# Routed expert tiles: the next rows turned ahead of the activations, and two register reads taken apart

## The chip, the cores and the metric

The kernel runs on one core of a Trainium2 chip. Its metric is the device time of one execution in microseconds; of several executions the median is taken.

## The reference

A gated cross-attention block is followed by a gated mixture of experts. The input x has 16 batches of 256 tokens with 512 features, 4096 tokens in all. The change touches only the last part:

```python
def _moe_forward(hidden_states, gate_w, expert_gate, expert_up, expert_down, shared_gate, shared_up, shared_down):
    x = hidden_states.reshape(-1, hdim)
    probs = jax.nn.softmax(x @ gate_w.T, axis=-1)
    routing_weights, selected = jax.lax.top_k(probs, TOP_K)                      # TOP_K = 2 of E = 8
    routing_weights = routing_weights / (routing_weights.sum(axis=-1, keepdims=True) + 1e-20)
    combine = jnp.sum(jax.nn.one_hot(selected, E) * routing_weights[..., None], axis=1)
    out = jax.nn.silu(x @ shared_gate.T) * (x @ shared_up.T) @ shared_down.T     # 704 wide
    g = jnp.einsum('nh,eih->nei', x, expert_gate)                                # 352 wide, per expert
    u = jnp.einsum('nh,eih->nei', x, expert_up)
    y = jnp.einsum('nei,ehi->neh', jax.nn.silu(g) * u, expert_down)
    return out + jnp.einsum('neh,ne->nh', y, combine)
x = x + tanh(g_xattn) * xattn(layernorm(x), ctx)      # first part
x = x + tanh(g_ffn) * _moe_forward(layernorm(x), ...) # second part
```

## The kernel before

The program has three stages, one after the other: the attention scores, the mixing with the output projection and the router's logits, and the feed-forward stage (`ffn_stage`). The last has two phases. In the first the shared expert runs over all batches, while the routing is computed and the experts' weights are split. In the second, which is the one changed, the 8192 pairs of a token and its expert are sorted by expert into **71 tiles** of 128 rows (NJ = 71, partly padded). It starts near 784 us.

Every float32 operand of TensorE is used as a sum of a high and a low part. ScalarE copies a value to a rounded format (the high part), and VectorE then computes the rest (the low part); the products are made with both and added up in PSUM. So every operand made on the chip passes ScalarE and then VectorE before TensorE can use it.

One routed tile j goes through these steps:

- **fetch** (GpSimd, line 1405): an indirect DMA gathers the tile's 128 rows of 512 values from DRAM into `xg`, a part of the tile `pair`, of which there are two.
- **turn_x** (TensorE, line 1465): four transposes of `xg` into the PSUM tile `x_ps`. There is one `x_ps`. **xe_high** (ScalarE, line 1158) and **xe_low** (VectorE, line 1349) make from it the two halves of `xt`, of which there are two.
- **up_routed** (TensorE, line 1509): 16 matmuls of `xt` with the expert's gate and up weights, which lie in the ring, into `mm_ps`. It begins only when xe_low of its tile is done.
- **silu_routed** (ScalarE, line 1148) and **h_routed** (VectorE, line 1339) make the activations `h`.
- **turn_h** (TensorE, line 1486): three transposes of `h` into `h_ps`; **ht_high** (ScalarE, line 1153) and **ht_low** (VectorE, line 1344) make the halves of `ht_split`.
- **down_routed** (TensorE, line 1524): 6 matmuls of `ht_split` with the down weights into `mm_ps`.
- **y_of** (ScalarE, line 1165) scales the result by the routing weight into `y_out`, another part of `pair`, of which there are two. It waits until the scatter of two tiles before has landed.
- **scatter** (GpSimd, line 1415): an indirect DMA adds the 128 rows to the output in DRAM. It waits for its own y and until the scatter of the tile before has landed, since two scatters may touch the same rows.

GpSimd's order is written out: fetch(i), then scatter(i-4), then fetch(i+1), and so on, so that between scatter(j-1) and scatter(j) stands fetch(j+4). Fetch(j) also waits until turn_x(j-2) has read the buffer.

TensorE's order is also written out, one round for each j:

```
up(j+1), read two registers for tile j+2, turn_h(j), turn_x(j+2), down(j-1)
```

The two registers are the ring buffer that holds the expert of the tile (line 1490), used as an offset by up and down, and the count that the semaphore `ex_loaded` must reach before up may start (line 1495). Both are read from the tile `experts` in SBUF by TensorE's sequencer, which also issues TensorE's instructions, in program order. ScalarE's order in a round is silu(j+1), ht_high(j), xe_high(j+2), y(j-1); VectorE's is h(j+1), ht_low(j), xe_low(j+2).

The ring has room for four experts. SyncE loads the weights of experts 2 to 7 in turn, each as soon as its buffer is free, in six pieces (line 1094) and a smaller last one (line 1097), and waits for each piece to land before it issues the next. These six loads run beside the tiles.

## Time and profile before

| | |
|---|---|
| median of 3 runs | 1238.09 us (1235.0 to 1242.79) |
| the profiled execution | 1241.13 us, its span 1239.2 us |
| mean granted TensorE clock of the profiled execution | 0.942 of full speed |
| PE busy (matmul) | 1081.4 us, 87% of the span |
| PEld busy (weight load) | 956.2 us, 77% |
| DVE busy | 611.9 us, 49% |
| ACT busy | 500.9 us, 40% |
| POOL busy | 575.0 us, 46% |
| L1509 up_routed, PE | 203.0 us busy in 1136 matmuls, idle before 21.1 us |
| L1524 down_routed, PE | 116.3 us busy in 426 matmuls |
| L1486 turn_h, PE | 36.8 us busy in 213 transposes, idle before 39.1 us |
| L1465 turn_x, PE | 43.2 us busy in 284 transposes (window from 780 us) |
| L1415 scatter, POOL | 113.0 us busy in 71 issues, idle before 236.6 us |

The span of the profile runs from the first to the last instruction, and the execution's own time lies 1.9 us above it. A matmul's length in the trace is longer than the time after which the next can start, so TensorE's idle time is read from the gaps, not from the busy share. PE is the matrix unit, PEld its weight loads, POOL is GpSimd, SPq is SyncE's queue.

### The profile page before, as it was taken

How to read it: one execution, taken by the hardware profiler on the slowest of the kernel's cores; microseconds unless marked ns; L12 is line 12 of the kernel's file. 1: busy time of each engine (PE TensorE's matmuls, PEld its weight loads, DVE VectorE, ACT ScalarE, POOL GpSimd, SP SyncE). 2: the span in 40 equal slices, each digit the busy share in tenths (PEclk: the TensorE clock that was granted, in tenths of full speed). 3: DMA queues.
4: the chain of work that ended last, by engine and by line, in shares of the span. 5: the costliest groups of instructions: out<-in, count | busy, mean ns of one | idle time of the engine just before them, and what ended most of it. 6: DMA issues, size and time to landing. Idle time of an engine off the chain costs nothing.

```text
span 1239.2 us, 21252 instructions
## 1 busy us (share of the span) xinstructions
PE 1081.4 (87%) x6586; PEld 956.2 (77%) x6586; DVE 611.9 (49%) x1170; ACT 500.9 (40%) x953; POOL 575.0 (46%) x531
## 2 busy tenths in 40 slices
PE   6999996999999996999889898888888888888883
PEld 5999985898988885889878787766776776677772
DVE  7766655776777775665444444322222322233221
ACT  3444444555455553434334333233333333333331
POOL 7898844666566650077730000144444443444442
PEclk7999998888899878999999898999999999999997
DMA  9988848676566646366777777588776867454543
GB/s 363 328 300 300 307 150 314 236 267 221 199 210 218 220 170 224 132 185 206 233 255 250 267 234 246 161 204 201 186 174 141 197 144 191 88 90 85 97 86 43
DMA packets 102956, 251.58 MB, mean 203 GB/s; under 512 B 13632, under 2 KB 22336, under 8 KB 102112
## 3 DMA queue, kind: packets, MB, share of 16 engines
q1 hardware_dynamic: 73568, 178.24, 42.5%
q0 software_dynamic: 24704, 63.93, 23.0%
q10 hardware_dynamic: 4608, 8.39, 1.8%
q8 instruction: 49, 0.80, 0.3%
q14 instruction: 27, 0.22, 0.1%
HBM read 146.30 MB, written 104.21 MB: 202 GB/s over the span
## 4 chain that ended last, share of the span: by engine, by line
PE 43%; DMA 17%; DVE 10%; issue 8%; ACT 4%; SPq 2%; POOL 1%; DVEq 0%; ACTq 0%; POOLq 0%
PE mm_ps L1509 13%; PE mm_ps L1524 7%; PE mm_ps L1438 6%; PE y_ps L903 5%; DMA out_dram<-pair,slots 4%; DMA c_in<-ctx_dram 3%; DMA expert_s<-halves 3%; DMA expert_s<-ht_split 3%; PE mm_ps L1450 3%; PE h_ps L1486 2%; PE x_ps L1465 2%; DMA pair<-xn_s,slots 2%; DMA out_dram<-acc 2%; PE u_ps L861 2%; PE o_ps L876 2%
## 5 line engine op out<-in xcount | busy, mean ns | idle before, releaser
L1415 POOL DMA_INDIRECT out_dram<-pair,slots x71 | 113.0, 1592 | 236.6 <-ACT pair L1165 160.9
L1509 PEld LDWEIGHTS mm_ps<-ring,xt 128*128 128x128 f32 x1136 | 182.9, 189 | 51.1 <-issue 50.9
L1509 PE MATMUL mm_ps<-ring,xt 128*128 x1136 | 203.0, 331 | 21.1 <-DVE xt L1349 18.9
L1438 PEld LDWEIGHTS mm_ps<-xt,ring 128*128 128x128 f32 x1408 | 185.2, 197 | 44.7 <-issue 37.3
L1438 PE MATMUL mm_ps<-xt,ring 128*128 128x256 f32 x1408 | 188.7, 288 | 33.3 <-DVE h L1294 24.4
L1339 DVE SCALAR_TENSOR_TENSOR h<-silu,mm_ps 128x352 f32<-128x352 f32 x71 | 37.0, 521 | 259.8 <-ACT silu L1148 259.8
L1405 POOL DMA_INDIRECT pair<-xn_s,slots x71 | 70.6, 995 | 174.8 <-issue 148.5
L1524 PE MATMUL mm_ps<-ring,ht_split 128*128 (+1 forms) x426 | 116.3, 408 | 0.0
L1148 ACT ACTIVATE silu<-mm_ps 128x352 f32<-128x352 f32 x71 | 33.0, 464 | 176.1 <-PE mm_ps L1509 176.1
L1450 PE MATMUL mm_ps<-ring,a_split 128*128 128x512 f32 x352 | 100.8, 406 | 3.3 <-DVE a_split L1304 3.3
L903 PE MATMUL y_ps<-ring 128*128 128x512 f32 x384 | 95.9, 407 | 7.5 <-DVE ring L780 7.5
L451 PE MATMUL w_ps<-ring 128*128 128x512 f32 x384 | 97.3, 403 | 2.3 <-ACT w_out L260 2.1
L836 POOL TENSOR_TENSOR w_out<-w_out,affine 128x512 f32<-128x512 f32 x32 | 41.2, 1287 | 115.4 <-ACT w_out L669 115.4
L903 PEld LDWEIGHTS y_ps<-ring 128*128 128x128 f32 x384 | 73.8, 196 | 25.2 <-DVE ring L780 9.7
L1524 PEld LDWEIGHTS mm_ps<-ring,ht_split 128*128 128x128 f32 (+1 forms) x426 | 75.0, 189 | 12.8 <-issue 0.4
L451 PEld LDWEIGHTS w_ps<-ring 128*128 128x128 f32 x384 | 71.0, 192 | 17.3 <-ACT w_out L260 2.6
L1389 POOL DMA_INDIRECT table_s<-put_rec,put_at x64 | 66.1, 1033 | 27.4 <-issue 14.6
L1165 ACT ACTIVATE pair<-mm_ps,slots 128x512 f32<-128x512 f32 x71 | 48.9, 689 | 60.1 <-PE mm_ps L1524 55.7
L1486 PE MATMUL h_ps<-ident,h 128*128 128x128 f32 x213 | 36.8, 282 | 39.1 <-issue 39.1
L1450 PEld LDWEIGHTS mm_ps<-ring,a_split 128*128 128x128 f32 x352 | 61.9, 196 | 11.1 <-DVE a_split L1304 3.7
L1486 PEld LDWEIGHTS h_ps<-ident,h 128*128 128x128 f32 x213 | 22.2, 140 | 57.2 <-issue 57.1
L861 PE MATMUL u_ps<-ring 128*128 128x256 f32 x384 | 60.1, 323 | 4.1 <-issue 2.7
(178 smaller groups left out, 1891.8 us busy)
## 6 DMA issues: line engine op xcount, KB each, us to landing
ring<-expert_s SPq DMA_DIRECT2D x36, 640.0 KB, 5.4
x_in<-x_dram SPq DMA_DIRECT2D x32, 512.0 KB, 6.1
xt_s<-xt_split SPq DMA_DIRECT2D x32, 512.0 KB, 2.6
xt<-xt_s SPq DMA_DIRECT2D x32, 512.0 KB, 6.5
ring<-shared_s SPq DMA_DIRECT2D x4, 2112.0 KB, 9.9
pair<-gu_dram SPq DMA_DIRECT2D x24, 352.0 KB, 4.3
ct_in<-ctx_t_dram SPq DMA_DIRECT2D x16, 512.0 KB, 6.4
c_in<-ctx_dram SPq DMA_DIRECT2D x16, 512.0 KB, 6.7
```

Source lines behind the costliest of these rows:

```text
L451: mm = pe.matmul(w_ps[:, :], a[:, k, q, c, :], w[:, c, :], start=(c == 0 and n == 0), stop=(c == KC - 1 and n == 2))
L861: mm = pe.matmul(u_ps[:, i, (h % 2) * S:(h % 2 + 1) * S], c[:, k, kt, h * HD:(h + 1) * HD], a[:, h, kt, :], start=(n == 0), stop=(n == 5))
L903: mm = pe.matmul(y_ps[:, q, :], a[:, q, c, :], w[:, c, :], start=(c == 0 and n == 0), stop=(c == KC - 1 and n == 2))
L1165: act.activation(y_out[:, k, :], y_routed(k), ACT.Identity, scale=slots[:, j, 1:2].bitcast(F32)).then_inc(y_ready, 1)
L1389: pool.indirect_dma_start(io["table_cells"], bass.IndirectOffsetOnAxis(ap=put_at[:, k, r, q:q + 1], axis=0), put_rec[:, k, r, q, :], None) ...
L1405: pool.indirect_dma_start(xg[:, k, :], None, io["xn_rows"], bass.IndirectOffsetOnAxis(ap=slots[:, j, 0:1], axis=0)).then_inc(xg_loaded[k], 16)
L1415: pool.indirect_dma_start(io["out_rows"], bass.IndirectOffsetOnAxis(ap=slots[:, j, 0:1], axis=0), y_out[:, k, :], None, compute_op=ALU.add ...
L1438: mm = pe.matmul(gu_shared(k, side), ring[:, at:at + P], xt[:, b % 2, :, p, c * P:(c + 1) * P], start=(c == 0 and p == 0), stop=(c == KC - ...
L1450: mm = pe.matmul(y_shared(b, q), a_split[:, n % 4, p, q * P:(q + 1) * P], ring[:, at:at + DIM], start=(r == 0 and p == 0), stop=(r == SR))
L1486: mm = pe.transpose(h_ps[:, c * P:(c + 1) * P], h[:, k, c * P:(c + 1) * P], ident[:, :])
L1509: mm = pe.matmul(gu_routed(k, side), xt[:, k, 0, p, c * P:(c + 1) * P], ring[:, bass.ds(r * EXW + at, INT)], start=(c == 0 and p == 0), st ...
L1524: mm = pe.matmul(y_routed(k), ht[0:rows, k, p, c * P:(c + 1) * P], ring[0:rows, bass.ds(r * EXW + part_start(p, KC + c), DIM)], start=(c = ...
```

## The change

In each round TensorE, ScalarE and VectorE handle the rows of tile j+2 (turn_x, xe_high, xe_low) ahead of the activations of tile j (turn_h, ht_high, ht_low). On TensorE the two register reads of a tile no longer stand together: the buffer's stands behind up(j+1), the needed count's behind turn_h(j).

```diff
@@ ScalarE
-                ht_high_of(j, k)
                 if j + 2 < NJ:
                     xe_high_of(j + 2, k)
+                ht_high_of(j, k)
@@ VectorE
-                ht_low_of(j, k)
                 if j + 2 < NJ:
                     xe_low_of(j + 2, k)
+                ht_low_of(j, k)
@@ TensorE
-            held = {}
-
-            def look_up(j):
-                held[j] = buffer(j), pe.value_load(experts[0:1, 2, j:j + 1], min_val=16, max_val=16 + 16 * PIECES * (E - 2))
+            held, needed = {}, {}
+
+            def look_up_buffer(j):
+                held[j] = buffer(j)
+
+            def look_up_needed(j):
+                needed[j] = pe.value_load(experts[0:1, 2, j:j + 1], min_val=16, max_val=16 + 16 * PIECES * (E - 2))
...
-                r, needed = held[j]
+                r = held[j]
...
-                wait_alone(pe, ex_loaded, needed, passed)
+                wait_alone(pe, ex_loaded, needed.pop(j), passed)
...
-            look_up(0)
-            look_up(1)
+            for j in range(2):
+                look_up_buffer(j)
+                look_up_needed(j)
...
                 if j + 2 < NJ:
-                    look_up(j + 2)
+                    look_up_buffer(j + 2)
+                    turn_x(j + 2, k)
                 turn_h(j, k)
                 if j + 2 < NJ:
-                    turn_x(j + 2, k)
+                    look_up_needed(j + 2)
                 if j >= 1:
                     down_routed(j - 1, 1 - k)
```

On TensorE, in the middle of a round before the change, between the last matmul of up(j+1) and the first of down(j-1) (TENSOR_LOAD with its two ISA is one register read; "waits" names the semaphores):

```order
L1509 MATMUL mm_ps<-ring,xt 128x352
L1490 TENSOR_LOAD experts
L1490 ISA x2
L1495 TENSOR_LOAD experts
L1495 ISA x2
L1486 MATMUL h_ps<-ident,h 128x128 [waits ht_low,h_ready]
L1486 MATMUL h_ps<-ident,h 128x128 x2
L1465 MATMUL x_ps<-ident,pair 128x128 [waits xe_low,xg_loaded0]
L1465 MATMUL x_ps<-ident,pair 128x128 x3
L1524 ISA [waits acc_ready,ht_low]
```

The same place on TensorE after the change (its lines behind the reads are numbered 3 higher, so that the second read is line 1498 and up's matmuls are line 1512):

```order
L1512 MATMUL mm_ps<-ring,xt 128x352
L1490 TENSOR_LOAD experts
L1490 ISA x2
L1465 MATMUL x_ps<-ident,pair 128x128 [waits xe_low,xg_loaded0]
L1465 MATMUL x_ps<-ident,pair 128x128 x3
L1486 MATMUL h_ps<-ident,h 128x128 [waits ht_low,h_ready]
L1486 MATMUL h_ps<-ident,h 128x128 x2
L1498 TENSOR_LOAD experts
L1498 ISA x2
```

One read and the four transposes of the rows have moved ahead of the three transposes of the activations, and one read now stands between these and down.

ScalarE in one round before:

```order
L1148 ACTIVATE silu<-mm_ps 128x352 [waits h_ready,gu_made]
L1153 ACTIVATE ht_split<-h_ps 128x384 [waits down_made,ht_made]
L1158 ACTIVATE xt<-x_ps 128x512 [waits gu_made,xe_made]
L1165 ACTIVATE pair<-mm_ps,slots 128x512 [waits scattered1,down_made]
```

and after:

```order
L1148 ACTIVATE silu<-mm_ps 128x352 [waits h_ready,gu_made]
L1158 ACTIVATE xt<-x_ps 128x512 [waits gu_made,xe_made]
L1153 ACTIVATE ht_split<-h_ps 128x384 [waits down_made,ht_made]
L1165 ACTIVATE pair<-mm_ps,slots 128x512 [waits scattered1,down_made]
```

The rows' high part now comes first of the two; y, with its wait for the scatter, stays last. GpSimd's and SyncE's orders are unchanged.

## Rows read from the trace of the kernel before

**Rows 1.** Busy time by engine (columns: window, its length, engines, PEclk, DMA).

```profile
804.26:1213.77 409.51, 349.81 (x1945) 289.54 (x1944) 117.65 (x201) 147.25 (x268) 172.55 (x133) 1.00 0.65 143
```

**Rows 2.** Timeline of one round: start us, length us, engine, work [idle before <-releaser].

```profile
950.82 1.59 POOL L1415 DMA_INDIRECT out_dram<-pair,slots  x1 [3.18 <-ACT pair L1165]
...
952.71 1.00 POOL L1405 DMA_INDIRECT pair<-xn_s,slots  x1 [0.30 <-issue]
...
952.92 0.52 PE L1486 MATMUL h_ps<-ident,h 128*128 128x128 f32 x3 [0.64 <-issue]
953.17 0.47 PEld L1465 LDWEIGHTS x_ps<-ident,pair 128*128 128x128 f32 x4
...
953.63 1.65 PE L1524 MATMUL mm_ps<-ring,ht_split 128*128 x6
953.91 0.60 ACT L1158 ACTIVATE xt<-x_ps 128x512 fp32r<-128x512 f32 x1
...
954.54 0.69 DVE L1349 SCALAR_TENSOR_TENSOR xt<-xt,x_ps 128x512 fp32r<-128x512 f32 x1
955.32 0.69 ACT L1165 ACTIVATE pair<-mm_ps,slots 128x512 f32<-128x512 f32 x1 [0.81 <-PE mm_ps L1524]
...
955.52 1.71 PE L1509 MATMUL mm_ps<-ring,xt 128*128 x9 [0.24 <-DVE xt L1349]
956.88 1.61 POOL L1415 DMA_INDIRECT out_dram<-pair,slots  x1 [3.16 <-ACT pair L1165]
```

**Rows 3.** Line 1490 in 950 to 960 us: the first register read, ns min/median/max.

```profile
L1490 PEldq TENSOR_LOAD <-experts x2: 298/304/310, 951.5 to 957.5; - x2
```

**Rows 4.** Line 1495 in 950 to 960 us: the second register read.

```profile
L1495 PEldq TENSOR_LOAD <-experts x2: 297/298/298, 952.2 to 958.2; - x2
```

**Rows 5.** Timeline at the end, where no register is read between the stages.

```profile
1215.14 0.49 PE L1486 MATMUL h_ps<-ident,h 128*128 128x128 f32 x3
```

**Rows 6.** Waits, 790 to 1225 us: who waited for whom, us in total, times, longest.

```profile
POOL out_dram L1415 <- ACT pair L1165: 160.9, 49, 7.9
POOL out_dram L1415 <- DMA out_dram<-pair,slots: 59.0, 18, 6.0
...
PEld x_ps L1465 <- DMA pair<-xn_s,slots: 6.4, 9, 1.5
```

**Rows 7.** Timeline of GpSimd, two scatters in a stretch without weight loads.

```profile
1063.85 1.59 POOL L1415 DMA_INDIRECT out_dram<-pair,slots  x1 [2.83 <-DMA out_dram<-pair,slots]
...
1069.60 1.59 POOL L1415 DMA_INDIRECT out_dram<-pair,slots  x1 [2.86 <-DMA out_dram<-pair,slots]
```

**Rows 8.** Timeline of GpSimd, the last two scatters.

```profile
1224.75 1.55 POOL L1415 DMA_INDIRECT out_dram<-pair,slots  x1 [3.89 <-ACT pair L1165]
1230.26 1.55 POOL L1415 DMA_INDIRECT out_dram<-pair,slots  x1 [3.96 <-DMA out_dram<-pair,slots]
```

**Rows 9.** Scatters, line 1415, in a stretch with weight loads: issue to landing.

```profile
DMA to landing us min/median/max: 4.8/4.9/5.0
```

**Rows 10.** Gathers, line 1405, in the same stretch.

```profile
DMA to landing us min/median/max: 6.0/6.2/6.7
```

**Rows 11.** Gathers, line 1405, in 1052 to 1208 us, without weight loads.

```profile
DMA to landing us min/median/max: 3.9/4.2/5.8
```

**Rows 12.** Timeline of SyncE's queue: the six pieces of each expert's weights.

```profile
788.11 21.01 SPq L1094 DMA_DIRECT2D ring<-expert_s  x6
...
819.13 26.90 SPq L1094 DMA_DIRECT2D ring<-expert_s  x6
...
857.48 29.32 SPq L1094 DMA_DIRECT2D ring<-expert_s  x6
...
906.41 29.73 SPq L1094 DMA_DIRECT2D ring<-expert_s  x6
...
961.37 29.38 SPq L1094 DMA_DIRECT2D ring<-expert_s  x6
...
1015.89 26.07 SPq L1094 DMA_DIRECT2D ring<-expert_s  x6
```

More of the change, by code:

```diff
@@ L1514, in down_routed @@
             def down_routed(j, k):
-                r, _ = held.pop(j)
+                r = held.pop(j)
                 pe.wait_ge(ht_low, j + 1)
```

## The prediction

> **What bounds the kernel now.** I read the busy times of the routed phase first, then one round in the timeline, then the waits. In the 409.5 us from the first routed scatter on, TensorE is the busiest engine, at a granted clock of 1.00, the 2.4 GHz level, throughout [rows 1]; the clock plays no part. The 133 GpSimd instructions there are 67 scatters and 66 gathers, so a round takes 409.5/67 = 6.11 us on average, and the undisturbed one 956.88 - 950.82 = 6.06 [rows 2].
>
> In that round TensorE stands still twice. Before turn_h it is idle for 0.64 us with nothing outstanding ("issue"). That is the register reads: the first starts at 951.5 [rows 3], the second at 952.2 [rows 4], turn_h at 952.92. So one read holds the sequencer for about 0.65 to 0.7 us. The first runs while matmuls that were issued earlier are still being worked off; the second is bare. Near the end, where no register is read, turn_h follows up without a gap [rows 5]. Before up TensorE is idle for 0.24 us on VectorE's xe_low: turn_x ends behind turn_h, then xe_high takes 0.60 and xe_low 0.69 [rows 2].
>
> TensorE is not the only circle of about six microseconds. Two others run through GpSimd, and the reader should see how near they are.
>
> - **The scatter's circle.** A scatter waits for the landing of the one before. In 18 of the rounds it is this landing, not y, that releases it [rows 6]. Where that is so, scatters are 1069.60 - 1063.85 = 5.75 us apart [rows 7], and in the tail, without gathers between, 5.51 [rows 8]. Landing alone is 4.9 us [rows 9].
> - **The gather's circle.** scatter(j-1) frees GpSimd, fetch(j+4) starts 1.89 us after it began, its rows land, turn_x(j+4) runs, and behind that in TensorE's order down(j+1), then y(j+1), then scatter(j+1): two rounds. From turn_x's first weight load (953.17) to the scatter is 3.71 us [rows 2]. Beside the loads of expert weights a gather lands after 6.2 us [rows 10], without them after 4.2 [rows 11]. So this circle asks (1.89 + 6.2 + 3.71)/2 = 5.90 us a round beside loads and 4.90 without. Beside loads it is 0.16 below TensorE's round, and late gathers already show [rows 6].
>
> **The change part by part.**
>
> *One read ahead of turn_x instead of two.* The one that stays starts at about 951.5, as before, and is over at 952.2, when up's last matmul is also through. The 0.64 us go; I take all of it.
>
> *Rows first.* turn_x no longer stands behind turn_h, so xe_high and xe_low start earlier by three transposes (seven take 953.63 - 952.92 = 0.71, so three 0.30), and xe_high no longer stands behind ht_high on ScalarE. xe_low ends about 2 us after turn_x begins; TensorE has turn_x, turn_h and down to do meanwhile, some 2.3 us. The 0.24 us wait goes. The activations' halves come later by about 0.6, but ht_low(j) is used only by down(j), a round later; nothing waits.
>
> *The second read, now between turn_h and down.* The trace shows no read at this place. It costs 0 at least, if the seven transposes, once issued, cover it as up's matmuls cover the first; 0.64 at most, bare as the second read is now. The transposes last 0.71 but need a little of that to be issued, and down's own wait and offset come after the read; I take 0.25, near the covered end, since rows 3 show a read that is covered.
>
> TensorE's own round is then 6.06 - 0.64 - 0.24 + 0.25 = 5.43. It stops being the bound: the scatter's circle is at 5.75. What is late next is the landing of a scatter, and behind it ScalarE in y, which waits for the scatter of two tiles before and holds silu and both high parts; TensorE then runs a round ahead and stops at xe_low. That is a shift of the wait, not another cost.
>
> *The gather's circle gets longer.* Three transposes (0.30) and what shows of the read (0.25) now lie between turn_x and down: 3.71 becomes 4.26. Beside loads it asks (1.89 + 6.2 + 4.26)/2 = 6.18 us a round, more than the 6.06 of now; without them 5.18, less than the scatter's 5.75.
>
> **The sum.** Six expert loads run [rows 12]. Six pieces span 162.4 us in total as five intervals and one issue; with the landing of the sixth and the smaller seventh I take 7/5 of it, 227 us, of which 16 lie before the first scatter: 211 us, or 34.5 rounds of 6.11. The other 32.5 rounds have no load beside them.
>
> - Without loads: 6.06 to 5.75 is 0.31 a round. Of the 18 rounds that already go at the scatter's pace I give half to these; 23.5 rounds x 0.31 = -7.3 us.
> - Beside loads: 34.5 x (6.18 - 6.11) = +2.4. Each of the five stretches entered from a free one begins with 2 x (5.75 - 5.18) = 1.1 us in hand, -5.7. Against that, disturbed rounds: now they cost 67 x 0.05 = 3.4 us on average because the circles behind TensorE catch up afterwards; with no such reserve I add as much again, +3.4. Together 0.
> - The two rounds before the first scatter: -0.7.
>
> Together -8.0 us. The profiled execution took 1241.1, so 1233.1; the median of the runs lies 3.0 below it, so **1230**.
>
> Bounds: the read at 0 gives 34.5 x 0.12 = 4 us less, at 0.64 34.5 x 0.2 = 7 more; gathers at 6.0 instead of 6.2 give 3.5 less, at 6.7, the longest of the stretch, 9 more.
>
> **The rivals.**
>
> 1. *The gather does not bind* (0.18). Its landing shortens, since it now meets other traffic, and the rounds beside loads also go at the scatter's pace: 25.5 of them gain 0.31, another -8, in all 1222. For it: outside the loads it lands after 4.2. Against: the order of scatter and gather on GpSimd does not change.
> 2. *TensorE's gain shows in full* (0.03). A round of 5.43 plus 0.05 of disturbance: 67 x 0.63 = -42 us, 1196. It needs a scatter that lands and is followed in under 5.4. Against: rows 7 and 8. The page "DMA: Bandwidth & Descriptors" of the Trainium skill, section "Anatomy of one DMA — SWDGE (gpsimd) path", gives a GpSimd transfer as about 2.0 us plus its bytes at 436 GB/s, an estimate of 2.6 us for the 256 KB of a tile; by that rule the scatter could not be the bound and this rival would be the result. The trace differs, with 4.9 us for the accumulating scatter [rows 9], and the measurement decides.
> 3. *Slower: the lengthened gather circle takes more than the rest gives* (0.09). The mechanism is the one above, its place is turn_x behind a late gather beside the loads. At 6.7 us a round is (1.89 + 6.7 + 4.26)/2 = 6.43: 34.5 x 0.32 = +11, the reserve on entry is gone, disturbances +3.4, against -8.0: 1244. It outweighs the gain from a landing of about 6.5 us on, or from 6.2 us on if in addition the read is bare.
> 4. *The read is only moved, not hidden* (0.10). 0.64 comes back before down. TensorE's round is 5.82, so the free rounds gain 0.24 (-5.6), and the gather's circle is 6.38 beside loads, +7 over the forecast there: about 1239. Against: rows 3.
>
> **How the numbers follow.** The forecast has 0.60. The range is 1219 to 1241: rival 1 with some room below, rival 4 and the upper bound of the read above; outside remain rival 2 and most of rival 3. Runs of this kernel tell about 1% (12 us) from no change. Faster by more than that, below 1225.7, takes rival 2, most of rival 1 and the lower edge of the forecast: 0.26. Slower by more than that, above 1250.5, takes the hard end of rival 3: 0.04. Within 1%: 0.70.
>
> **What would show it.** In the timeline of a free stretch: no issue gap before turn_x, a gap of about 0.25 before down, up starting without a wait on xe_low where nothing is late; scatters 5.7 to 5.8 us apart, released by a DMA in most rounds instead of 18; y waiting for a scatter. Beside loads: turn_x waiting for the gathered rows in most rounds, scatters about 6.1 apart. A round of 5.4 anywhere would refute the scatter's circle; rounds of 5.75 beside loads with a gather still at 6.2 would refute the gather's; a gap of 0.6 before down would refute the covered read.

## The result, and where the time went

The changed kernel is not faster but slower: 1249.4 us (1237.3 to 1253.8, 7 runs) against 1237.0 (1232.6 to 1242.8, 7 runs) for the kernel before on the same chip, a ratio of 1.009 with the interval 1.0047 to 1.0133. The forecast was 1230, its range ended at 1241. The profiled execution of the changed kernel took 1248.8 us, that of the kernel before 1241.1, so this pair differs by 7.7 us. In short, TensorE's round became shorter as forecast, but beside the loads of expert weights the gathered rows then come late, and y and the scatter behind them with them.

The chain of work that ended last has changed hands, as foreseen. In the changed kernel's page it reads (shares by engine, then by line):

```profile
DMA 35%; PE 18%; DVE 11%; issue 9%; ACT 5%; SPq 2%; POOL 2%; DVEq 0%; POOLq 0%; ACTq 0%
DMA out_dram<-pair,slots 17%; DMA pair<-xn_s,slots 7%; PE mm_ps L1438 4%; PE y_ps L903 4%; DMA expert_s<-ht_split 3%; PE mm_ps L1527 3%; DMA out_dram<-acc 3%; DMA expert_s<-halves 3%; DMA c_in<-ctx_dram 2%; POOL out_dram L1415 2%; PE mm_ps L1450 2%; DVE xt_split L787 2%; DVE acc L1315 1%; DVE o_stats L727 1%; DVE x_xn L745 1%
```

Before, TensorE held 43% of the chain and DMAs 17%:

```profile
PE 43%; DMA 17%; DVE 10%; issue 8%; ACT 4%; SPq 2%; POOL 1%; DVEq 0%; ACTq 0%; POOLq 0%
```

TensorE is no longer the bound of the routed phase. The busy times of the changed kernel over the same 67 rounds, from the first scatter to the 68th, answer to [rows 1] (columns as there):

```profile
802.50:1221.70 419.20, 361.23 (x1950) 311.58 (x1949) 112.11 (x201) 143.02 (x268) 172.57 (x134) 0.95 0.62 140
```

The phase takes 419.2 us instead of 409.5, and the granted clock, 1.00 throughout before, is 0.95 on average. The waits of 790 to 1235 us answer to [rows 6] (who waited for whom, us in total, times, longest):

```profile
POOL out_dram L1415 <- DMA out_dram<-pair,slots: 142.8, 49, 5.8
POOL out_dram L1415 <- ACT pair L1165: 86.4, 18, 7.6
...
PEld x_ps L1465 <- DMA pair<-xn_s,slots: 68.9, 49, 4.2
...
PEld mm_ps L1527 <- issue: 15.9, 53, 0.9
...
PE mm_ps L1512 <- DVE xt L1349: 1.3, 1, 1.3
```

The wait of up for xe_low, the last row, was this in the kernel before:

```profile
PE mm_ps L1509 <- DVE xt L1349: 18.9, 69, 1.6
```

Four of these are what the forecast said. The scatter is now released by the landing of the one before in 49 rounds instead of 18. Up waits for xe_low once instead of in every round. The second register read shows as an issue gap before down in most rounds. And turn_x waits for its gathered rows in 49 rounds instead of 9, 68.9 us instead of 6.4, which is more than the 34.5 rounds beside loads for which it was forecast. In the row of the scatters that y releases lies the miss: there are only 18, but GpSimd waits 4.8 us in each on average, where it was 3.3 (160.9 us in 49 rounds, [rows 6]). The longest wait says nothing here: the 7.6 us, and the 7.9 before, are those of the first scatter of the phase. One sign of the forecast is missing too: y waiting for a scatter, of which there are two cases, both at the very end.

**A free stretch**, without weight loads beside it. The timeline of the changed kernel, which answers to [rows 2] (start us, length us, engine, work, idle before and its releaser):

```profile
1091.25 1.59 POOL L1415 DMA_INDIRECT out_dram<-pair,slots  x1 [2.57 <-DMA out_dram<-pair,slots]
...
1091.86 0.66 PE L1465 MATMUL x_ps<-ident,pair 128*128 128x128 f32 x4 [0.45 <-DMA pair<-xn_s,slots]
...
1092.35 0.49 PE L1486 MATMUL h_ps<-ident,h 128*128 128x128 f32 x3
...
1092.89 1.67 PE L1527 MATMUL mm_ps<-ring,ht_split 128*128 x6
...
1093.18 0.69 DVE L1349 SCALAR_TENSOR_TENSOR xt<-xt,x_ps 128x512 fp32r<-128x512 f32 x1 [0.72 <-ACT xt L1158]
...
1094.40 2.73 PE L1512 MATMUL mm_ps<-ring,xt 128*128 x16
...
1096.68 1.59 POOL L1415 DMA_INDIRECT out_dram<-pair,slots  x1 [2.54 <-DMA out_dram<-pair,slots]
...
1102.06 1.59 POOL L1415 DMA_INDIRECT out_dram<-pair,slots  x1 [2.48 <-DMA out_dram<-pair,slots]
```

The scatters stand 5.43 and 5.38 us apart. Turn_x and turn_h follow each other, the read shows as 0.28 before down, and xe_low is over at 1093.87, before up begins at 1094.40. This is the picture that was forecast, a little faster than its 5.75. The forecast had also said that a round of 5.4 anywhere would refute the scatter's circle, and here is one of 5.38. The rows show what that sign had left out: the scatter still waits for the landing of the one before, and that landing came earlier. The 40 rounds whose middle lies outside the loads have a median of 5.56 us; their mean, with the disturbed ones, is 5.75. Before, 35 such rounds had a mean of 5.97 and a median of 5.97.

**A stretch beside the loads.** GpSimd's timeline, and turn_x of the same time:

```profile
939.65 1.59 POOL L1415 DMA_INDIRECT out_dram<-pair,slots  x1 [6.48 <-ACT pair L1165]
941.55 0.99 POOL L1405 DMA_INDIRECT pair<-xn_s,slots  x1 [0.30 <-issue]
946.19 1.59 POOL L1415 DMA_INDIRECT out_dram<-pair,slots  x1 [3.64 <-DMA out_dram<-pair,slots]
948.08 1.00 POOL L1405 DMA_INDIRECT pair<-xn_s,slots  x1 [0.30 <-issue]
951.89 1.59 POOL L1415 DMA_INDIRECT out_dram<-pair,slots  x1 [2.81 <-DMA out_dram<-pair,slots]
953.79 0.99 POOL L1405 DMA_INDIRECT pair<-xn_s,slots  x1 [0.30 <-issue]
960.12 1.59 POOL L1415 DMA_INDIRECT out_dram<-pair,slots  x1 [5.34 <-ACT pair L1165]
...
965.58 1.59 POOL L1415 DMA_INDIRECT out_dram<-pair,slots  x1 [2.56 <-DMA out_dram<-pair,slots]
```

```profile
954.31 0.67 PE L1465 MATMUL x_ps<-ident,pair 128*128 128x128 f32 x4 [2.15 <-DMA pair<-xn_s,slots]
...
954.80 0.82 PE L1486 MATMUL h_ps<-ident,h 128*128 128x128 f32 x3
...
955.75 2.78 PE L1527 MATMUL mm_ps<-ring,ht_split 128*128 x6
...
958.57 0.69 ACT L1165 ACTIVATE pair<-mm_ps,slots 128x512 f32<-128x512 f32 x1 [2.42 <-PE mm_ps L1527]
...
960.92 0.60 PE L1465 MATMUL x_ps<-ident,pair 128*128 128x128 f32 x4
```

Follow one turn of the gather's circle. The scatter starts at 946.19, the fetch behind it at 948.08, turn_x of its rows at 954.31, 6.2 us after the fetch, and the scatter two rounds on at 960.12. That is 13.93 us for two rounds, where the forecast had 1.89 + 6.2 + 4.26 = 12.35. The first two terms are met to a few hundredths. The third, from turn_x to the scatter, is 5.81 instead of 4.26, and the reason stands mostly in the row of down: six matmuls take 2.78 us, where they took 1.65 [rows 2]. The windows of these microseconds show why (the number behind POOL's is the granted clock):

```profile
948.00:951.40 3.40, 3.40 (x19) 3.14 (x20) 1.15 (x2) 1.30 (x3) 1.00 (x1) 1.00 0.89 150
951.40:954.80 3.40, 1.25 (x9) 0.96 (x8) 0.52 (x1) 0.46 (x1) 2.59 (x2) 1.00 0.62 154
954.80:958.20 3.40, 3.26 (x11) 2.39 (x10) 1.15 (x2) 1.09 (x2) 0.00 (x0) 0.50 0.58 129
```

TensorE had been at 1.00, then stood still for 2.15 us before turn_x, waiting for the rows, and from 954.8 to 958.2 it was granted 0.50, the 1.2 GHz level. Call such a stretch at 0.50 a dip. The kernel before has none in its routed phase, and no wait of TensorE over 1.3 us. The changed one has 11, ten of 3.4 us and one of 6.8, each with a wait for gathered rows of 1.6 to 3.9 us that ended at most 2.5 us before it began, or reached into it; six further waits, of 1.3 to 3.0 us, went without one. The Trainium skill, "TensorE: Matmul & The Clock Gate", section "What's actually happening", tells of a clock that follows how busy the engine has been of late. The trace agrees: all 11 dips stand at waits.

The two rounds are also not equal. The gathers of even and of odd tiles form two circles, woven into each other: 946.19 to 951.89 is a round of 5.70 and 951.89 to 960.12 one of 8.23. One circle is late, and the other only waits for its turn, since scatters go one after the other. Of the 67 rounds 14 last over 7 us, before 5.

**The account of the phase.** Each of the 67 rounds can be cut at three points of the trace: the scatter's landing, the moment its successor's y is ready if that is later still, and the next scatter. I worked these sums out from the scatters' and y's times and the landings in the two traces. A round counts as beside loads here if it begins while a piece of weights is under way; y counts as late in a round from 0.1 us on:

| us over 67 rounds | before | changed |
|---|---|---|
| landing of the scatter | 334.5 | 333.6 |
| y later than the landing | 14.5 (45 rounds, longest 0.8) | 26.6 (15 rounds, longest 3.0) |
| GpSimd's reaction, 0.9 a round | 60.5 | 58.9 |
| together | 409.5 | 419.1 |
| y later, beside loads / in free rounds | 7.4 / 7.1 | 23.9 / 2.7 |

The free rounds paid back 4.4 of the 7.1 us that y was late in them, and the rounds beside loads lost 16.5. (Counted by the middle of a round it is 2.4 and 14.5: a few late rounds lie on the edge of a load.) So the loss is y that comes late there, rare and large where it was frequent and small. The first line holds the second lesson of the table. Already before, landing and reaction made up 395 of the 409.5 us. With these as they were, all that a faster TensorE could win in this phase was 14.5 us. They are not quite fixed, though: the best kernel below has landings of 326.2.

### The profile page after: what moved, and what is told of

Same layout as the page of the kernel before. It is cut to its first block, busy times and chain, and to the rows that moved or that the text cites. A ratio compares the mean times of both kernels' runs of the same rounds, so it can differ in the third digit from the quotient of the medians.

```text
span 1246.9 us, 21252 instructions
## 1 busy us (share of the span) xinstructions
PE 1090.6 (87%) x6586; PEld 975.5 (78%) x6586; DVE 598.1 (48%) x1170; ACT 496.7 (40%) x953; POOL 574.7 (46%) x531
## 3 DMA queue, kind: packets, MB, share of 16 engines
q0 software_dynamic: 24704, 63.93, 22.3%
## 4 chain that ended last, share of the span: by engine, by line
DMA 35%; PE 18%; DVE 11%; issue 9%; ACT 5%; SPq 2%; POOL 2%; DVEq 0%; POOLq 0%; ACTq 0%
DMA out_dram<-pair,slots 17%; DMA pair<-xn_s,slots 7%; PE mm_ps L1438 4%; PE y_ps L903 4%; DMA expert_s<-ht_split 3%; PE mm_ps L1527 3%; DMA out_dram<-acc 3%; DMA expert_s<-halves 3%; DMA c_in<-ctx_dram 2%; POOL out_dram L1415 2%; PE mm_ps L1450 2%; DVE xt_split L787 2%; DVE acc L1315 1%; DVE o_stats L727 1%; DVE x_xn L745 1%
## 5 line engine op out<-in xcount | busy, mean ns | idle before, releaser
L1512 PEld LDWEIGHTS mm_ps<-ring,xt 128*128 128x128 f32 x1136 | 191.7, 194 | 14.1 <-issue 8.3
L1527 PE MATMUL mm_ps<-ring,ht_split 128*128 (+1 forms) x426 | 128.7, 442 | 3.2 <-issue 1.5
L1527 PEld LDWEIGHTS mm_ps<-ring,ht_split 128*128 128x128 f32 (+1 forms) x426 | 83.1, 207 | 29.5 <-issue 15.9
L1465 PE MATMUL x_ps<-ident,pair 128*128 128x128 f32 x284 | 47.4, 291 | 56.0 <-DMA pair<-xn_s,slots 54.2
L1465 PEld LDWEIGHTS x_ps<-ident,pair 128*128 128x128 f32 x284 | 32.0, 144 | 71.6 <-DMA pair<-xn_s,slots 68.9
L1349 DVE SCALAR_TENSOR_TENSOR xt<-xt,x_ps 128x512 fp32r<-128x512 f32 x71 | 48.8, 687 | 72.8 <-ACT xt L1158 71.7
```

Of the source, the lines that this page charges most:

```text
L1349: dve.scalar_tensor_tensor(out=xt[:, k, 0, 1, :], in0=xt[:, k, 0, 0, :].bitcast(F32), scalar=1.0 - SPLIT, in1=x_ps[:, :], op0=ALU.mult, op ...
L1465: mm = pe.transpose(x_ps[:, c * P:(c + 1) * P], xg[:, k, c * P:(c + 1) * P], ident[:, :])
L1512: mm = pe.matmul(gu_routed(k, side), xt[:, k, 0, p, c * P:(c + 1) * P], ring[:, bass.ds(r * EXW + at, INT)], start=(c == 0 and p == 0), st ...
L1527: mm = pe.matmul(y_routed(k), ht[0:rows, k, p, c * P:(c + 1) * P], ring[0:rows, bass.ds(r * EXW + part_start(p, KC + c), DIM)], start=(c = ...
```

## The experiments

"Rounds" below are from scatter to scatter, and "y late" is the sum of the second line of the table, worked out in the same way from the profiled execution of each. Such a sum belongs to one execution, and executions differ: landings alone by some 10 us over the phase.

The theories were these, numbered as in the expectations. **Theory 1**: the gather, which stands behind the scatter in GpSimd's order, has become the bound beside the loads, the two rounds of its circle have no reserve left, and the dips of the clock make it longer still. **Theory 2**: denser scatters and gathers make the DMAs land later, whatever TensorE's order. **Theory 3**: ScalarE, held in y until a scatter has landed, holds back xe_high. A **clock theory** came later: the dips are what costs the time. One of the two parts of the change could also be bad and the other good.

**The two parts alone.** First the reads apart, in the old order of stages:

```diff
                 if j + 2 < NJ:
                     look_up_buffer(j + 2)
-                    turn_x(j + 2, k)
                 turn_h(j, k)
                 if j + 2 < NJ:
+                    turn_x(j + 2, k)
                     look_up_needed(j + 2)
```

(ScalarE and VectorE as before.) 

> One part of the change alone: the two register reads stand apart (one ahead of turn_h, one between turn_x and down), while turn_h, ht_high and ht_low stay ahead of turn_x, xe_high and xe_low. Theory 1, the gather's circle (scatter, next fetch, landing, turn_x, down, y, scatter two rounds later), lengthened by the change and, once TensorE waits long enough for its clock to fall, lengthened again: only the read, about 0.25 us, lies on it here, so it asks (1.89 + 6.2 + 3.96)/2 = 6.03 us beside the weight loads and stays near the round of before. Free rounds go to about 5.7. The routed phase becomes 5 to 10 us shorter, 1229 to 1233 us in all, with at most two dips of the clock in it. Theory 2, that denser scatters and gathers in themselves make the DMAs land later beside the loads, whatever TensorE's order: the loss beside the loads comes here too, 1240 us or more. Theory 3, that ScalarE, held in y by the scatter's landing, holds back xe_high: as theory 2, since y waits here too.

Measured: 1252.2 us (1249.6 to 1254.8) against 1239.9, a ratio of 1.009, 1.0069 to 1.0111. The expectation of theory 1, at most 1233 us and two dips, missed: there are 9 dips. Taken alone, this result is what theories 2 and 3 asked for. This part alone brings the whole loss of the change.

Then the rows first with the reads together:

```diff
                 if j + 2 < NJ:
                     look_up_buffer(j + 2)
+                    look_up_needed(j + 2)
                     turn_x(j + 2, k)
                 turn_h(j, k)
-                if j + 2 < NJ:
-                    look_up_needed(j + 2)
```

> The other part alone: turn_x, xe_high and xe_low ahead of turn_h, ht_high and ht_low, with both register reads together ahead of turn_x. Theory 1: the three transposes (0.30 us) lie on the gather's circle, 4.01 in place of 3.71, the reads do not, since TensorE does them while it would wait for the rows anyway: (1.89 + 6.2 + 4.01)/2 = 6.05 us beside the loads, TensorE's own round 6.06 - 0.24 = 5.82, so free rounds 5.8: 1232 to 1238 us, fewer than six dips of the clock. Theories 2 and 3: beside the loads as slow as the whole change, 7 us a round, 1245 us or more.

Measured: 1240.0 us (1231.5 to 1249.9, 10 runs), ratio 1.001, 0.9979 to 1.0041. No gain and no loss, between what theory 1 (up to 1238) and theories 2 and 3 (from 1245) expected. In its profiled execution, which at 1246.1 is one of the slower ones, y was late by 12.2 us and the clock dipped 5 times; with the reads apart it was 22.0 us and 9 dips. By the terms of the forecast the reads apart take 0.64 - 0.25 = 0.39 out of TensorE's round, which brings it to 5.67, and the rows first 0.24, which leaves it at 5.82, just above the scatter's pace. That would make the first kernel wait for gathers more than the second, but the profiles show it the other way round (turn_x waits 47.3 us there and 66.6 here). So why the one loses and the other doesn't was not found. That the difference is again one of late y fits: 9.8 us of it between the two profiled executions, whose landings are alike (343.4 and 343.9), and 12 us between the medians.

**The changed kernel once more**, with another set of runs.

> The changed kernel once more, unedited, for a second trace and times beside the others of this job: 1246 to 1252 us; some ten dips of the clock in the routed phase; y late after the scatter's landing by 20 to 30 us in all, against 14.5 before. The scatter's mean landing in the free stretches (4.73 us in the first trace, 4.86 to 4.98 in all others) tells whether that was this execution or this kernel.

Measured: 1245.4 us (1240.4 to 1254.6, 10 runs), ratio 1.0075, 1.0039 to 1.011; 13 dips, y late by 25.0 us. The loss repeats, and so do the rare late rounds, 14 of them. Its split repeats only in part: 17.6 us beside loads and 7.4 in free rounds, so here the free rounds paid nothing back. The scatter's mean landing in free rounds is 4.76 us, after 4.73 in the first trace and 4.86 before, which speaks for a trait of this kernel.

**The gather ahead of the scatter.** GpSimd issues fetch(j+4) ahead of scatter(j-1) instead of behind it, in the changed kernel and in the one before:

```diff
-            for i in range(NJ + 4):
+            for i in range(NJ + 5):
...
-                if i >= 4:
-                    scatter(i - 4, i % 2)
+                if i >= 5:
+                    scatter(i - 5, (i - 5) % 2)
```

The gather then no longer waits for the landing of a scatter, and the circle of the gather is cut. In the changed kernel:

> The changed kernel with one other edit: GpSimd issues fetch(j+4) ahead of scatter(j-1), not behind it, so that the gather starts as soon as turn_x(j+2) has freed its buffer. Theory 1: the gather's circle then no longer passes a scatter; it is turn_x, gather, turn_x, under 8 us for two rounds even at a landing of 6.7, and nothing is late. Rounds of about 5.5 us beside the loads too instead of 7.0, no dips of the clock in the routed phase: 27 x 1.5 = 40 us less than the changed kernel, about 1209 us. Theory 2: the traffic is as dense or denser, so the rounds beside the loads stay near 7 us and the time near 1249. Theory 3: ScalarE is held in y as before, so at most a small part returns, 1240 or more.

Measured: 1222.4 us (1220.0 to 1225.4), ratio 0.985, 0.9826 to 0.9874. The waits of its routed phase:

```profile
PEld x_ps L1465 <- DMA pair<-xn_s,slots: 37.7, 33, 2.3
...
POOL out_dram L1415 <- ACT pair L1165: 18.2, 5, 5.2
...
POOL out_dram L1415 <- DMA out_dram<-pair,slots: 12.8, 4, 3.9
```

Turn_x waits for its rows for 37.7 us instead of 68.9, and no scatter is held up by y any more once the first have gone: the y late of 26.6 us becomes 0.0, and no round lasts over 7 us. The clock dips 3 times, and TensorE still waits for rows in 33 rounds. (Most of the scatter's wait is filed under "issue" here. It still ends at the landing of the one before.) Theory 1's direction holds; its size, 1209, does not, since a round stays at landing plus reaction, 5.88 us on average.

Theories 2 and 3 expected 1249 and at least 1240 here, and the traces speak against both as well. Gathers issued from 790 to 1050 us landed after 3.7/5.9/7.2 us (min/median/max) in the kernel before and 4.0/5.2/8.0 in the changed one, and the scatters' landings sum to 334.5 and 333.6, so DMAs did not land later as a whole. And y waits for a scatter twice in the changed kernel, but 34 times, for 90.9 us in all, in this faster one:

```profile
ACT pair L1165 <- DMA out_dram<-pair,slots: 90.9, 34, 4.8
```

In the kernel before:

> The kernel before with the same edit on GpSimd. Theory 1: there TensorE's own round of 6.06 us is the bound and the gather's circle lies 0.16 us below it, so only the few late gathers (10 us of waits in all, mostly absorbed) are won: 1229 to 1236 us. Theory 2 expects no change. If it came near 1209 as well, the register reads and the order of the change would be worth nothing.

Measured: 1231.9 us (1229.2 to 1237.2), ratio 0.9938, 0.9911 to 0.9964. As expected: little, because there TensorE's round of 6.06 is behind it. y is late by 10.4 us in 36 rounds, 0.5 at most.

**Each part with the gather ahead.** The edit above, put on the reads apart and on the rows first:

> Reads apart, old order of rows and activations, and the gather issued ahead of the scatter. With the gather off the scatter's path the bound is the scatter's landing and what follows it, 5.88 us a round, as long as TensorE's own round (about 5.7 here) is below: as the changed kernel with the gather ahead, 1219 to 1226 us. If the order of rows and activations matters once the gather is out of the way, it stays nearer to 1230.

> Rows first, both reads together, and the gather issued ahead of the scatter. TensorE's own round is 5.8 us here, just under the scatter's 5.88, so y is late at times: 1222 to 1229 us, between the changed kernel with the gather ahead (1222) and the kernel before with it (1232).

Measured: 1211.5 us (1208.7 to 1216.9), ratio 0.979, 0.973 to 0.9851, and 1213.3 (1207.2 to 1217.8), ratio 0.9795, 0.9728 to 0.9862. Both beat both kernels, and both lie below what was expected (1219 to 1226 and 1222 to 1229): the size was missed. Of the reads apart with the gather ahead:

```profile
POOL out_dram L1415 <- ACT pair L1165: 16.6, 5, 3.9
...
PEld x_ps L1465 <- DMA pair<-xn_s,slots: 9.3, 14, 2.2
```

```profile
1103.06 1.59 POOL L1415 DMA_INDIRECT out_dram<-pair,slots  x1 [2.65 <-issue]
1104.96 1.00 POOL L1405 DMA_INDIRECT pair<-xn_s,slots  x1 [0.30 <-PE x_ps L1465]
1108.62 1.59 POOL L1415 DMA_INDIRECT out_dram<-pair,slots  x1 [2.67 <-issue]
1110.52 0.99 POOL L1405 DMA_INDIRECT pair<-xn_s,slots  x1 [0.30 <-issue]
1114.26 1.59 POOL L1415 DMA_INDIRECT out_dram<-pair,slots  x1 [2.75 <-issue]
...
1119.74 1.60 POOL L1415 DMA_INDIRECT out_dram<-pair,slots  x1 [2.58 <-issue]
```

```profile
805.00:1185.00 380.00, 353.77 (x1936) 294.54 (x1934) 112.80 (x201) 143.04 (x268) 169.74 (x131) 0.99 0.67 150
```

Turn_x waits 9.3 us for gathered rows in the whole phase, scatters stand 5.5 to 5.6 apart, the granted clock is 0.99, and y is never later than the landing. The same edit of TensorE's program that cost 0.9% behind the old order of GpSimd is worth 1.5% (0.979 against 0.9938) behind the new one. In the profiled executions the phases differ by 19.8 us, 10.4 of it late y and 7.9 landings. This is the result on which the explanation rests: it was not the work on TensorE that was bad, but the circle of the gather that it ran into.

**The loads taken away.** In these two, six of an expert's seven weight transfers move only 16 columns each, so that the products of experts 2 to 7 are of old weights; all else stays:

```diff
-                    sp.dma_start(ring[:, at + i * width:at + (i + 1) * width].bitcast(F32),
-                                 io["expert_piece"](x, i * width, width)).then_inc(ex_loaded, 16)
+                    sp.dma_start(ring[:, at + i * width:at + i * width + 16].bitcast(F32),
+                                 io["expert_piece"](x, i * width, 16)).then_inc(ex_loaded, 16)
```

> The changed kernel, where six of the seven pieces of each expert's weights carry 16 columns instead of 1365, so the tiles are computed with stale weights and only the time of the traffic is left out. All theories that place the loss beside the weight loads: gathers land after 4.2 us everywhere, no dips, rounds of 5.5 to 5.75 throughout: 67 x 5.6 = 375 us for the 419 of now, about 1205. If the rounds of 8 us stayed, the loss would not come from the loads.

> The kernel before with the same small weight loads (stale weights). TensorE's own round of 6.0 us bounds every round: 67 x 6.0 = 402 us for the 409.5 of now, about 1231. The change would then be worth some 25 us where no loads run beside it, the sign turned round by the loads alone.

Measured: the changed kernel 1227.5 us (1222.0 to 1236.2, 8 runs), ratio 0.9893, 0.9857 to 0.9928; the kernel before 1228.1 (1224.9 to 1231.5), ratio 0.9886, 0.9841 to 0.9932. The second came as expected, the first 22 us later than expected. But the pair answers the question it was sent for: without the loads the change neither loses nor wins, to within some 4 us, where it loses 12 with them. The loss sits beside the loads. That nothing is won outside them agrees with the table below: y is late by 3.1 us less, and the landings sum to 7.8 us more. With the small loads TensorE still waits for rows, in 56 rounds, and nearly harmlessly:

```profile
POOL out_dram L1415 <- DMA out_dram<-pair,slots: 180.1, 59, 4.7
...
PEld x_ps L1465 <- DMA pair<-xn_s,slots: 62.4, 56, 3.8
...
POOL out_dram L1415 <- ACT pair L1165: 41.4, 9, 7.6
```

Here 62.4 us of waiting for rows go with 9.0 us of y late. Time that an engine waits says nothing until it is set against the reserve behind it.

**The clock by itself.** In 28 tiles beside the loads TensorE does six transposes of the unit matrix, whose result is not used, before it waits for the gathered rows, so that it stands still for less long:

```diff
             def turn_x(j, k):
+                if j in BESIDE:
+                    pe.wait_ge(xe_low, j)
+                    for c in range(6):
+                        pe.transpose(x_ps[:, 0:P], ident[:, :], ident[:, :])
```

> The changed kernel, and TensorE makes 6 further transposes of a constant (0.65 us, into x_ps, which the real ones then overwrite) ahead of its wait for the gathered rows, in the 28 turn_x that lie beside weight loads and nowhere else. The clock theory: TensorE waits for a late gather in lumps of two microseconds, its granted clock then falls to the lower level, down and up run slower, and since down lies on the gather's circle the loss feeds itself; turn_x to scatter takes 5.3 to 6.1 us then, 4.2 to 4.35 at the full clock. With the filler most dips go, turn_x to scatter comes back to 4.3, the rounds beside the loads from 7.0 to about 6.3: 27 x 0.7 = 19 us less than the changed kernel, about 1231. The rival, that the length of the gathers alone decides and the clock does not matter: the filler is hidden in the wait, and the time stays at 1245 to 1252.

Its control waits in the same way and reads a register in place of the transposes, so that it takes time without work:

```diff
+                if j in BESIDE:
+                    pe.wait_ge(xe_low, j)
+                    buffer(j)
```

> The control for the filler: at the same 28 places one further register read, the same delay to TensorE (0.64 us) without any work in the array. The clock theory: the array idles as long as before, the dips stay, rounds beside the loads of 6.7 to 7, 1243 to 1250 us. If instead the delay in itself is what helps, since it takes TensorE's round back over the gather's circle as in the kernel before, this kernel and the filler come out the same, 1231 to 1240.

Measured: with the transposes 1252.3 us (1242.9 to 1256.6, 8 runs), ratio 1.010, 1.0066 to 1.0133; with the read 1256.1 (1252.6 to 1257.4), ratio 1.0115, 1.0072 to 1.0157. Both expectations missed, the first by 21 us, the second by 6. The profiled execution of the transposes, the fastest of its eight, has 3 dips instead of 11, y late by 13.9 us instead of 26.6, and its rounds beside loads have a median of 6.3 against 6.84, near the 6.18 of the forecast. That is what the clock theory asks for. The granted clock of the eight runs agrees: a median of 0.939 over the whole program, after 0.929 in the changed kernel. Yet its phase takes 418.4 us and has 15 rounds over 7 us, because the landings sum to 345.6 instead of 333.6. So the dips do make y later where they fall, and taking most of them away did not make the kernel faster than the changed one.

That does not clear the clock. The transposes also take time, and what this costs is in the control, the same delay without work: with 15 dips and 20 rounds over 7 us it is the slowest of all. The two differ by 3.8 us in their medians and by 4.4 in their means, which is little more than their noise; the intervals of their ratios overlap. So a few us for the clock are possible beside a like price of the delay, and no run separates them from the loss of the change.

**The gather later in the kernel before.** Two small memsets on GpSimd ahead of each fetch:

```diff
             def fetch(j, k):
+                if j >= 5:
+                    wait(pool, late, 2 * (j - 5))
+                    pool.memset(top1[:, :, :], 0.0).then_inc(late, 1)
+                    pool.memset(top2[:, :, :], 0.0).then_inc(late, 1)
```

> The kernel before, TensorE, ScalarE and VectorE untouched; GpSimd writes two small unused tiles between a scatter and the next gather from tile 5 on, which starts the gather by an estimated 0.5 to 0.7 us later, as much as the change puts on the same circle between turn_x and down. The circle theory: scatter, gather, turn_x, down, y, scatter asks (1.89 + 0.6 + 6.2 + 3.71)/2 = 6.2 us beside the loads, y comes late there, and the kernel becomes slower by 5 to 12 us, 1243 to 1250, with the loss in y's lateness beside the loads. If the loss of the change were one of TensorE's order in itself, or of the speed of the free rounds, this kernel would stay at 1237 to 1241.

Measured: 1238.3 us (1235.5 to 1242.5, 10 runs), ratio 1.0006, 0.998 to 1.0032. Not slower. The memsets moved the fetch by only 0.43 us, to 2.33 behind the scatter's start. y late rose from 14.5 to 22.3 us, but not where theory 1 has it: by 2.1 beside the loads and by 5.7 in the free rounds. The landings of this execution summed to 327.8, 6.7 fewer. With a landing of 6.2 the gather's circle asks 11.8 for two rounds, and two of this kernel's rounds last 12.2, so a delay of 0.43 takes up what is in hand and no more. The edit was too small to speak for or against the theory.

The phases side by side, from the profiled execution of each ("dips" are stretches of the phase at a granted clock of 0.50):

| kernel | 67 rounds, us | landings | y late | dips | ratio of the runs |
|---|---|---|---|---|---|
| before | 409.5 | 334.5 | 14.5 | 0 | 1 |
| changed | 419.1 | 333.6 | 26.6 | 11 | 1.009 |
| changed, again | 418.2 | 334.3 | 25.0 | 13 | 1.0075 |
| reads apart | 424.4 | 343.4 | 22.0 | 9 | 1.009 |
| rows first | 415.0 | 343.9 | 12.2 | 5 | 1.001 |
| changed, gather ahead | 394.1 | 337.2 | 0.0 | 3 | 0.985 |
| before, gather ahead | 403.2 | 334.1 | 10.4 | 0 | 0.9938 |
| reads apart, gather ahead | 383.4 | 326.2 | 0.0 | 1 | 0.979 |
| rows first, gather ahead | 384.2 | 326.3 | 0.6 | 0 | 0.9795 |
| changed, small loads | 406.3 | 338.8 | 9.0 | 6 | 0.9893 |
| before, small loads | 403.3 | 331.0 | 12.1 | 0 | 0.9886 |
| transposes | 418.4 | 345.6 | 13.9 | 3 | 1.010 |
| extra read | 428.3 | 338.5 | 30.9 | 15 | 1.0115 |
| before, gather later | 411.0 | 327.8 | 22.3 | 1 | 1.0006 |

## Why the prediction was wrong

Point by point, by its own steps.

- **TensorE's round of 5.43.** Right in its parts. The gap before turn_x is gone, the wait on xe_low is down to a single one, and the moved read shows before down as 0.23 to 0.32 us in most rounds where 0.25 was taken. The row "L1527 <- issue" sums 53 such gaps to 15.9 us, 0.30 each.
- **The scatter's circle becomes the bound in the free rounds.** Right in kind. It was sized at 5.75 and came out at a median of 5.56, with three rounds under 5.4, the value that was said to refute it; they too end with the landing and GpSimd's reaction. What keeps TensorE at this pace is not ScalarE in y, as forecast, but turn_x, which waits for a gather that starts only behind the scatter. The gain of 7.3 us came out smaller: y could be late by only 7.1 us in those rounds, and 2.7 remained (7.4 in the repeated run), because gathers are late outside the loads too, now and then.
- **From turn_x to the scatter 4.26 us.** Right at the full clock: 4.22 to 4.35 in the 4 late rounds that had it. But in the other 11 it was 5.2 to 6.1, ten of them beside the loads and each in a dip of the clock. This is the term that was mis-sized, and the sentence behind it was "the clock plays no part". It was read off a kernel in which TensorE was the bound and hardly ever stood still, and carried to one in which it waits. With 5.7 in its place the circle asks (1.89 + 6.2 + 5.7)/2 = 6.9 us a round beside loads, where the forecast had 6.18, and the measured median of those rounds is 6.84. The agreement is partly luck: not every one of these rounds is in a dip, and with most dips gone (the transposes) 15 rounds over 7 us remained.
- **"Beside loads: together 0."** This is the step that failed. It was +2.4 for the circle, -5.7 for the reserve on entry and +3.4 for disturbances. In the account of the phase the rounds beside loads lost 16.5 us of late y, which went from 7.4 to 23.9. Up to 13.5 of the 23.9, 1.35 in each of the 10 slow rounds, is the clock; the rest is late gathers. The step also averaged: it took one landing for all and spread a late gather over two rounds. The gathers behind the 10 slow rounds landed after 4.9 to 8.0 us, 6.4 on average, while the median of all that were issued from 790 to 1050 us is 5.2. In the trace one of the two woven circles is late by 2 to 3 us and the other waits for it.
- **The reserve on entry, -5.7.** No row shows such a gain. Argued from GpSimd's order: a gain in TensorE's lead cannot pile up, because the gather of tile j+4 is issued only behind scatter j-1: however far TensorE runs ahead, the gather comes no earlier.
- **The rivals.** What happened is rival 3, the lengthened gather circle, given 0.09 and 1244 us. It was tied to a landing of 6.7 us. The median landing did not rise; what lengthened the circle in its late turns was the clock, and in four of the ten slow rounds also a landing of 6.7 to 8.0. Rivals 1, 2 and 4 are out: turn_x waits for the gather in 49 rounds, no scatter follows another under 5.3 us, and the read is hidden for the larger part.

The whole could have been bounded more simply. The scatter's landing and GpSimd's reaction already filled 395 of 409.5 us. With the landings as they were, the best case of the change was therefore -14.5 us and the worst had no such limit, while the forecast put 0.26 on faster by more than 1% and 0.04 on slower. (The result, 0.9% slower, is just inside the band within 1% that had 0.70, but outside the range in us.)

**What is shown and what is open.** Shown: the loss needs the loads (the pair with small loads); it lies with the gather behind the scatter (the gather ahead turns 1.009 into 0.985, and for the reads apart 1.009 into 0.979, and y is never late then); the dips stand at the waits. Not shown: how much of the time the dips cost. Argued from the circle it is up to 13.5 us of late y, but the transposes removed most of them in a profiled execution and the runs stayed slow, at a delay of their own that no run took off. Also open is why the reads apart alone lose and the rows first alone do not, and why the landings of the scatters sum to 326 us in some kernels and to 345 in others. The two with the gather ahead and one part of the change have the shortest; the same edit on the whole change has 337.2, 11 us more, which is as much as it stays behind them. No run took that apart.

## What to carry to other kernels

Before an engine is sped up, write down every circle that passes the stage, with its length over the number of rounds that it spans, and set the saving against the nearest one: here 395 of 409.5 us were already spoken for by the landing of a scatter and GpSimd's reaction to it. Where a transfer is issued behind another's wait, put it ahead first; here the engine's shorter round then paid (1.009 became 0.979 for the same edit of TensorE). And an engine that changes from bound to waiting may lose its clock, so the durations after the wait are not to be taken from the rows of the kernel in which it never waited.

## What the runs showed of the hardware

- **The clock fell where TensorE waited for rows.** The kernel before had a granted clock of 1.00 for 433 us, with no wait over 1.3 us. In the same phase of the changed one 11 dips to 0.50, ten of 3.4 us and one of 6.8, came with waits for gathered rows of 1.6 to 3.9 us; six waits of 1.3 to 3.0 us came without one. Behind one such wait six matmuls of down took 2.78 us instead of 1.65, and the three transposes of turn_h 0.82 instead of 0.49.
- **The sum of the scatters' landings is set by a few long ones.** Scatters, from issue to landing, in 850 to 1180 us of the changed kernel and of the reads apart with the gather ahead (us min/median/max):

```profile
DMA to landing us min/median/max: 4.5/4.8/6.7
```

```profile
DMA to landing us min/median/max: 4.3/4.8/6.6
```

The median over the 67 rounds hardly moves between any two kernels here, 4.74 to 4.95 us, and yet the means range from 4.87 to 5.16, 19 us over 67 rounds. Most of the difference is in few, long landings: with the reads apart and the gather ahead (326.2 us) 2 are over 5.5 us, with the transposes (345.6 us) 12. What makes them long is open.
- **A read of a register by TensorE's sequencer takes about 0.65 us and is for the larger part hidden behind seven transposes** that were issued before it: 0.30 us of it show on average.
